# One projection phase for four quarters, an earlier start of each stage, and two engines' chunk code written out

## The chip, the cores and the metric

The kernel runs on one core of a Trainium2 chip. The metric is device time in microseconds (us) of one execution; the median of three runs is what counts. In all texts PE is TensorE, PEld its weight loads, ACT is ScalarE, DVE is VectorE, POOL is GpSimd and SP is SyncE, which here only issues transfers. SPq and ACTq are transfers issued by SP and ACT.

## The reference

Rows x (8192 x 512, float32) are normalised. One branch is a gated delta rule over 16 heads of 32, the other a projection in quantised 8-bit floats; both are added to x. Cut to what matters:

```python
xn = _layernorm(x, axis=-1)
q, k, v = silu(xn @ Wq), silu(xn @ Wk), silu(xn @ Wv)
log_f = log_sigmoid(xn @ Wf1 @ Wf2); gamma = -sigmoid(xn @ Wg)
k = l2norm(k); a = k * gamma[..., None]          # by heads
def step(S, inp):                                # 8192 steps, state 32 x 32 a head
    S1 = S + at[..., :, None] * einsum('bhk,bhkv->bhv', kt, S)[..., None, :]
    S2 = exp(gft)[..., None] * S1
    S3 = S2 + at[..., :, None] * einsum('bhk,bhkv->bhv', kt, S2)[..., None, :] + kt[..., :, None] * vt[..., None, :]
    return S3, einsum('bhk,bhkv->bhv', qt, S3)
out = stack([z, z, o], axis=2).reshape(B, 3 * N, H, HD)[:, -N:]   # z is zero
out = layernorm(out * sigmoid(xn @ Wo1 @ Wo2)) * ln_w @ Wout
y = (fp8(xn / s_in) @ fp8(kernel / s_k)) * (s_in * s_k) + bias
return x + out + y
```

Only the last third of the rows keeps outputs o, so q is needed only for the last half of the rows, quarters 2 and 3.

## The kernel before, in words

The rows are worked in four quarters of 2048 (`NQ`), each in four blocks of 512 (`NB`, `BT`). The program is a row of phases; between two of them all transfers land, the semaphores are cleared, all engines meet at a barrier, and POOL gives every new semaphore a count of one.

**project** runs twice, first for quarters 0 and 1 (tiles named `p_`), then for quarters 2 and 3 with `Wq` (tiles `pq_`). Its SP issues all weights, the scales `scal` and then the first rows of x; DVE waits for all loads (L478), makes constants, quantises the kernel of the 8-bit branch (L487 to L491) and only then takes statistics of the first block (L500). A block goes: statistics, normalised rows on DVE (L521), transposes on PE (L609) read by ACT into `xnT` (L400), small products, decay gate z (L539), k, v and q products, the 8-bit product (L637) scaled by ACT into `yb` (L455), sums on POOL (L372, L373), and stores. ACT's, DVE's and SP's first quarter of a phase stands in a `Fori` of one turn and the second behind it; PE has one `Fori` over both quarters.

**chunks** takes 16 items (a quarter and a group of four heads), each of eight pieces of 256 rows with 16 states. Item i is made while item i-1 is solved and item i-2 is carried through its states, so there are 18 passes of `body`. The items from `NOQ` = 8 on have q, the passes from 10 on also make outputs. PE, ACT and DVE stand in `run`: passes 0 and 1 straight, 2 to 6 a `Fori`, 7 straight, 8 and 9 a `Fori`, 10 to 14 a `Fori`, the rest straight. A state goes PE (L1231) to ACT (L953) and back. Behind the last piece of an item, DVE puts transposed parts in place (L1207), and ACT the last (L1048); then the next item's first piece begins (DVE L1092, ACT L953, PE L1231). At the phase's start POOL sets nine tiles to zero and makes masks (L892 to L916), then DVE copies the zero state into `psP` (L1074, L1075) and gives SP its counts; only then SP loads the first `c_src` (L796). In item 0 ACT issues loads of `wout`, `lnw` and `wo2` (L1057 to L1061) at its third piece.

**finish** takes the kept rows in 11 pairs of blocks. SP loads the gate rows `g1` in two parts (96 KB, then 928 KB), outputs o and rows r. PE makes gates (L1508), ACT the sigmoid (L1414), DVE the product (L1455) and its variance (L1464), ACT the root (L1419, L1421), DVE the normalised rows (L1472 to L1480), PE two more products. ACT's order is gates(0), gates(1), root(0), and so on.

Of the kernel before, what the change touches and what calls it, by code (L numbers as in the profile page):

```python
# [10 lines left out]
P = 128  # L11
# [37 lines left out]
class Count:  # L49
# [56 lines left out]
def program(nc, x_d, Wq_d, Wk_d, Wv_d, Wf1_d, Wf2_d, Wg_d, Wo1_d, Wo2_d, lnw_d, Wout_d,  # L106
# [11 lines left out]
    with ExitStack() as top:  # L118
# [55 lines left out]
def project(nc, sems, ctx, consts, scratch, x_r, out_r, Wq_d, Wk_d, Wv_d, Wf1_d, Wf2_d, Wg_d, Wo1_d,  # L174
            kern_d, sin_d, sk_d, bias_d, has_q, q0, q1):

    tag = "pq" if has_q else "p"
# [11 lines left out]
    wq = sb("wq", [P, KD, D]) if has_q else None  # L189
# [18 lines left out]
    qt = sb("qt", [P, NG, BT]) if has_q else None  # L208
# [9 lines left out]
    JA = 4 + 1 + 4 + 4 + (4 if has_q else 0) + 4  # L218
# [3 lines left out]
    NLOAD = 12 if has_q else 11  # L222
    loaded = sem("weights_loaded")
# [3 lines left out]
    act_psum = Count(sem("act_psum_full"), JA)  # L227
    act_free = Count(sem("act_psum_free"), JA)
# [33 lines left out]
    turns = q1 - q0  # L262
# [10 lines left out]
    with nc.Block() as block:  # L273
        def store_block(sp, i, s):
            n = i * NB + s
            it = (i + q0) * NG
# [9 lines left out]
            sp.dma_start(scratch["g1"][:, bass.ds((i * NB + (q0 * NB + s)) * BT, BT)], g1).then_inc(stored_g, 16)  # L286
# [18 lines left out]
            row = (i * NB + (q0 * NB + s)) * BT  # L305
# [3 lines left out]
        def _(sp):  # L309
            for dst, src in ((wk[:], Wk_d), (wv[:], Wv_d), (wsm[:, :, 0:HD], Wf1_d), (wsm[:, :, HD:G0], Wo1_d),  # L310
                             (wsm[:, :, G0:G0 + H], Wg_d), (kraw[:], kern_d)) \
                    + (((wq[:], Wq_d),) if has_q else ()):
                sp.dma_start(dst, src.rearrange("(k p) n -> p k n", p=P)).then_inc(loaded, 16)
            sp.dma_start(wf2[:], Wf2_d).then_inc(loaded, 16)
            sp.dma_start(bias[:], bias_d.rearrange("(a n) -> a n", a=1).to_broadcast([P, D])).then_inc(loaded, 16)
            for c, s in ((0, sin_d), (1, sk_d)):
                sp.dma_start(scal[:, c:c + 1], s.rearrange("(a n) -> a n", a=1).to_broadcast([P, 1])).then_inc(loaded, 16)
            sp.dma_start(scal[:, 2:3], sin_d.rearrange("(a n) -> a n", a=1).to_broadcast([P, 1])).then_inc(loaded, 16)
            def load_block(i, s):
# [4 lines left out]
                row = (i * NB + (q0 * NB + s)) * BT  # L324
# [3 lines left out]
            def turn(i, last):  # L328
                for s in range(NB):
# [4 lines left out]
                    store_block(sp, i, s)  # L334

            load_block(0, 0)
            in_turns(sp, turn)
            sp.wait_ge(stored_y, 16 * turns * NB + 1)
            sp.wait_ge(stored_g, 16 * turns * NB + 1)
            for sm in (stored_k, stored_a, stored_v, stored_lf) + ((stored_q,) if has_q else ()):  # L340
                sp.wait_ge(sm, 16 * PB * turns * NB + 1)

        @block.gpsimd
        def _(pool):
            pool.sem_inc(yo_ready.sem, NT)
            with pool.Fori(0, turns) as i:
                for s in range(NB):
# [21 lines left out]
                    pool.wait_ge(stored_y, n * 16 + 1)  # L369
                    for j in range(NT):  # L370
# [6 lines left out]
        def _(act):  # L377
# [12 lines left out]
            def turn(i, last):  # L390
                for s in range(NB):
# [4 lines left out]

                    def take(out, func, done=None, scale=1.0, rows=P):
# [69 lines left out]
        def _(dve):  # L467
# [56 lines left out]
            def turn(i, last):  # L524
                for s in range(NB):
# [1035 lines left out]
```

## Time and profile before

| what | us |
|---|---|
| median of three runs | 4348.65 (4342.12 to 4349.02) |
| the profiled execution | 4342.98, its span 4341.3 |
| PE busy | 3607.5 (83%) |
| DVE busy | 2425.9 (56%) |
| ACT busy | 1869.7 (43%) |
| POOL busy | 648.1 (15%) |
| stages in the profiled execution: projection of quarters 0 and 1, of 2 and 3, chunks, finish | to about 503, to about 1120, to about 4170, to 4341 |

The busy shares are averages over four stages. PE is the busiest engine in each of the long stages, and is not busy at all for some tens of us where one phase ends and the next begins. A row of the timeline gives the start, the duration, the engine with its line and operation, and in brackets how long the engine had been idle and what ended that; "issue" there means that the engine waited for nothing that the profile shows.

### The profile page before, as it was taken

What the parts mean: (1) busy time and instruction counts of PE and PEld (TensorE: products, weight loads), DVE (VectorE), ACT (ScalarE), POOL (GpSimd) and SP (SyncE); (2) the same over time, 40 slices, a digit from 0 to 9 for tenths busy, and PEclk for the clock granted to TensorE, in tenths of its full rate; (3) what the DMA queues carried; (4) which work ended last, traced back from release to release, by engine and by line L of the source; (5) the groups of instructions that cost most, each with busy time, mean ns of one, the idle gap of its engine ahead of it and who ended that gap; (6) DMA issues with size and microseconds to landing.
All of it is one profiled execution on the core that took longest, in us unless ns stands there. A gap on an engine that the chain in (4) does not pass through costs nothing. (4 is left out here: it accounts for less than half of the span.)

```text
span 4341.3 us, 219423 instructions
## 1 busy us (share of the span) xinstructions
PE 3607.5 (83%) x96292; PEld 2609.7 (60%) x96308; DVE 2425.9 (56%) x4281; ACT 1869.7 (43%) x4641; POOL 648.1 (15%) x325
## 2 busy tenths in 40 slices
PE   5999489999235999999999999888888888877868
PEld 2444134444135877877778778776676677766633
DVE  3555443543487765755757667576685776740014
ACT  3666254554223343343343443454454444533334
POOL 3666444645300000000000000000000000000000
PEclk9899789999555555555555555798898998976768
DMA  2333422332343533434435444455464554522223
GB/s 77 115 114 111 146 71 89 120 108 100 122 144 120 173 133 129 173 131 155 152 125 175 136 144 158 151 182 163 148 199 153 189 168 156 183 91 79 79 78 99
DMA packets 338393, 579.62 MB, mean 134 GB/s; under 512 B 95555, under 2 KB 181487, under 8 KB 338085
## 3 DMA queue, kind: packets, MB, share of 16 engines
q1 hardware_dynamic: 333321, 569.85, 39.9%
q10 hardware_dynamic: 4796, 6.71, 0.4%
q8 instruction: 97, 1.59, 0.1%
q14 instruction: 179, 1.47, 0.1%
HBM read 274.12 MB, written 268.79 MB: 125 GB/s over the span
## 5 line engine op out<-in xcount | busy, mean ns | idle before, releaser
L1231 PE MATMUL c_psP<-c_scur,c_mb 64*32 64x32 f32 (+1 forms) x24832 | 936.1, 216 | 230.9 <-ACT c_scur L953 149.9
L953 ACT ACTIVATE c_scur<-c_psP 128x64 f32<-128x64 f32 x2047 | 453.9, 222 | 1374.5 <-PE c_psP L1231 1339.1
L1231 PEld LDWEIGHTS c_psP<-c_scur,c_mb 64*32 64x32 f32 (+1 forms) x24832 | 682.0, 121 | 374.0 <-issue 270.7
L1251 PE MATMUL c_psD<-c_lqx,c_rr 32*32 32x32 f32 (+1 forms) x16384 | 510.6, 233 | 187.1 <-DVEq L1136 174.8
L1284 PEld LDWEIGHTS c_psM<-c_ysb,c_ld 32*64 32x64 f32 x16384 | 479.4, 185 | 131.4 <-issue 69.1
L1251 PEld LDWEIGHTS c_psD<-c_lqx,c_rr 32*32 32x32 f32 x16384 | 390.9, 131 | 241.1 <-issue 199.4
L1284 PE MATMUL c_psM<-c_ysb,c_ld 32*64 32x32 f32 (+1 forms) x16384 | 524.5, 266 | 0.0
L1251 PE MATMUL c_psC<-c_lqx,c_r 32*32 32x16 f32 (+1 forms) x16384 | 472.8, 203 | 27.0 <-issue 26.9
L933 POOL COPY c_save<-c_save 128x64 f32<-128x64 f32 x34 | 11.6, 342 | 2945.5 <-ACTq L960 2942.7
L1251 PEld LDWEIGHTS c_psC<-c_lqx,c_r 32*32 32x32 f32 x16384 | 424.1, 137 | 29.1 <-issue 29.0
L785 DVE TENSOR_TENSOR c_tmp<-c_tl 128x120 f32<-128x120 f32 (+14 forms) x480 | 408.2, 850 | 56.2 <-DVE c_rec L1155 42.1
L787 DVE TENSOR_TENSOR c_tl<-c_tl,c_tmp 128x120 f32<-128x120 f32 (+14 forms) x480 | 408.5, 851 | 16.6
L1264 PE MATMUL c_psY<-c_rc,c_tt 32*32 32x32 f32 (+1 forms) x16384 | 301.2, 230 | 40.0 <-DMA c_rc<-rec_scr 25.4
L1279 PE MATMUL c_psM<-c_gq,c_eye 32*64 32x256 f32 (+1 forms) x2048 | 282.4, 633 | 19.8 <-issue 11.8
L1125 DVE TENSOR_TENSOR c_rr<-c_src,c_en 128x512 f32<-128x512 f32 x128 | 89.1, 696 | 373.9 <-PE c_psC L1251 359.2
L1264 PEld LDWEIGHTS c_psY<-c_rc,c_tt 32*32 32x32 f32 x16384 | 249.2, 133 | 69.9 <-issue 52.2
L1455 DVE TENSOR_TENSOR f_o<-f_o,f_gate 128x1024 f32<-128x1024 f32 x11 | 13.4, 1219 | 321.7 <-ACT f_gate L1414 321.7
L998 ACT ACTIVATE c_mb<-c_psM 128x512 f32<-128x512 f32 (+1 forms) x256 | 180.1, 703 | 26.6 <-PE c_psM L1284 22.8
L949 ACT ACTIVATE c_osb<-c_psP 128x256 f32<-128x256 f32 x260 | 99.9, 384 | 152.3 <-PE c_psP L1231 150.4
L1207 DVE COPY_PREDICATED c_tl<-c_lmask,c_psC 128x256 f32<-128x256 uint32 x32 | 14.9, 466 | 210.3 <-ACT c_ttr L1039 208.0
L562 DVE TENSOR_SCALAR pq_kss<-pq_psD 128x512 f32<-128x512 f32 x32 | 22.1, 692 | 196.3 <-PE pq_psD L631 195.6
L615 PE MATMUL pq_psA<-pq_xnT,pq_wk 128*128 128x512 f32 x256 | 120.4, 631 | 0.0
(263 smaller groups left out, 5476.1 us busy)
## 6 DMA issues: line engine op xcount, KB each, us to landing
lv_scr<-c_lv SPq DMA_DIRECT2D x128, 512.0 KB, 5.8
c_ld<-lv_scr SPq DMA_DIRECT2D x128, 512.0 KB, 3.7
rec_scr<-c_rec SPq DMA_DIRECT2D x128, 384.0 KB, 4.0
c_rc<-rec_scr SPq DMA_DIRECT2D x128, 384.0 KB, 3.7
c_src<-src_scr SPq DMA_DIRECT2D x64, 656.0 KB, 6.3
c_src<-src_scr SPq DMA_DIRECT2D x64, 528.0 KB, 5.7
c_tt<-c_ttr SPq DMA_DIRECT2D x128, 256.0 KB, 2.7
gq_scr<-c_gq SPq DMA_DIRECT2D x64, 384.0 KB, 7.4
```

The source lines that it names most:

```text
L615: last = nc.tensor.matmul(ps[0:rows, :], w(kd), xnT[:, b, kd, :], start=(kd == 0), stop=(kd == KD - 1))
L785: ch.link(eng.tensor_tensor(t, col, row, ALU.mult))
L787: ch.link(eng.tensor_tensor(acc, acc, t, ALU.add))
L949: done = act.activation(osb[:, b, k - OB + 1:k + 1].rearrange("p u x -> p (u x)"), psP[:, 2 * HD:(OB + 1) * 2 * HD], ACT.Copy)
L953: act.activation(scur[:, (k + 1) % 2], psP[:, 0:2 * HD], ACT.Copy).then_inc(s_done, 1)
L998: act.activation(mb[:, us, :, 0:yw].rearrange("p u h x -> p h u x"), psM[:].rearrange("p (h x) -> p h x", h=2)[:, :, 0:RB * yw].rearrange( ...
L1125: dve.tensor_tensor(rr[0][:].rearrange("p u (c s m) -> p (u c) s m", c=2, m=2), kk, nn, ALU.mult)
L1231: last = nc.tensor.matmul(psP[side.start:side.start + w, y:y + HD], mb[side, k, h // 2, m0:m0 + w], scur[side, k % 2, h // 2 * HD:(h // 2 ...
L1251: last = nc.tensor.matmul(ps[r, o:o + n], rr[k][r, u], lqx[r, u, x:x + n], start=True, stop=True)
L1264: last = nc.tensor.matmul(psY[r, o:o + yw], tt[r, u], rc2[r, u * RWQ:u * RWQ + yw], start=True, stop=True)
L1279: nc.tensor.matmul(psM[side, x:x + RB * yw], eye[r], gq2[r, half * RB * yw:(half + 1) * RB * yw], start=True, stop=False)
L1284: last = nc.tensor.matmul(psM[side, x:x + yw], ld2[r, half * RB + u], ysb[r, half, u * yw:(u + 1) * yw], start=False, stop=(u == RB - 1))
```

## The change

There are four parts. First, `project` runs once, for four quarters, with one set of tiles (`p_`). Quarters 0 and 1 (no q) stand in a `Fori` of two turns on all engines; behind it ACT, DVE and SP have a `Fori` of one turn and a straight quarter, PE a `Fori` of two turns. SP issues the first rows of x before all else, then the scales, then weights, each with its own semaphore; DVE makes constants before it waits, and quantises the kernel behind the first normalised rows. Second, in chunks POOL makes only `eye` first, DVE itself sets the four tiles that its first piece writes in part, and the rest of POOL's tiles is waited for later (`late`); the state's first copy moves to the end of item 0. Third, ACT and DVE have all 18 passes of the chunk code written out (`run_written_out`); PE and POOL keep their loops. Fourth, ACT loads all of `g1` (four transfers of 256 KB) in item 0, behind `wo2`; finish has no load of it, and ACT there makes the root of pair 0 before the gates of pair 1.

```diff
-        for has_q, q0, q1 in ((False, 0, 2), (True, 2, NQ)):
-            phase(project, ..., bias_d, has_q, q0, q1)
+        phase(project, consts, scratch, x_r, out_r, Wq_d, Wk_d, Wv_d, Wf1_d, Wf2_d, Wg_d, Wo1_d,
+              kern_d, sin_d, sk_d, bias_d)
...
     def in_turns(eng, turn):
-        with eng.Fori(0, turns - 1) as i:
-            turn(i, False)
-        turn(turns - 1, True)
+        with eng.Fori(0, Q0) as i:
+            turn(i, False, False)
+        with eng.Fori(Q0, turns - 1) as i:
+            turn(i, True, False)
+        turn(turns - 1, True, True)
...
+            with pe.Fori(0, Q0) as i:
+                turn(i, False)
+            with pe.Fori(Q0, turns) as i:
+                turn(i, True)
...
-            for t in (lqx, rr[1], vm, tl, rec, mb, ysb, scur, eye):
+            link(pool.memset(eye[:], 0.0))
...
+            pool.sem_inc(setup, 1)
+            for t in (tl, mb, ysb, scur):
                 link(pool.memset(t[:], 0.0))
...
+                for q in range(NQ):
+                    act.dma_start(weights["g1"][:, q * QT:(q + 1) * QT], scratch["g1"][:, q * QT:(q + 1) * QT]).then_inc(weights_in, 16)
...
-            dve.tensor_copy(psP[:, 0:2 * HD], scur[:, 0]).then_inc(states_made, 1)
-            dve.memset(psP[:, 2 * HD:512], 0.0).then_inc(states_made, 1)
-            dve.wait_ge(states_made, 2 + 1)
+            for t in (lqx, rr[1], vm, rec):
+                dve.memset(t[:], 0.0).then_inc(states_made, 1)
+            dve.wait_ge(states_made, 4 + 1)
...
+    def run_written_out(body, last):
+        for i in range(ITEMS + 2):
+            make = i < ITEMS
+            body(i, i >= NOQ, make, 1 <= i <= ITEMS, i >= 2, i >= NOQ + 2, i + 1 >= NOQ if i + 1 < ITEMS else None)
+        last()
...
             gates(0)
-            gates(1)
             for j in range(PAIRS):
                 rsqrt(j)
+                if j == 0:
+                    gates(1)
                 turned(j)
```

SP at the start of the first projection phase, before; `p_wk` and `p_wv` are weights, `p_kraw` the 8-bit branch's kernel, `p_scal` the scales, `p_x` the rows:

```order
L313 DMA p_wk<-in_L_attn_Wk 128x4x512
L313 DMA p_wv<-in_L_attn_Wv 128x4x512
L313 DMA p_wsm<-in_L_attn_Wf 128x4x32
L313 DMA p_wsm<-in_L_attn_Wo 128x4x32
L313 DMA p_wsm<-in_L_attn_Wg 128x4x16
L313 DMA p_kraw<-in_L_ffn_kernel 128x4x512
L314 DMA p_wf<-in_L_attn_Wf 32x512
L315 DMA p_bias<-in_L_ffn_bias 128x512
L317 DMA p_scal<-in_L_ffn_input_scale 128x1
L317 DMA p_scal<-in_L_ffn_kernel_scale 128x1
L318 DMA p_scal<-in_L_ffn_input_scale 128x1
L325 DMA p_x<-in_L_attn_x 128x4x512 [waits p_rows_ready]
```

The same place now:

```order
L331 DMA p_x<-in_L_attn_x 128x4x512 [waits p_rows_ready]
L344 DMA p_scal<-in_L_ffn_input_scale 128x1
L344 DMA p_scal<-in_L_ffn_kernel_scale 128x1
L345 DMA p_scal<-in_L_ffn_input_scale 128x1
L323 DMA p_wsm<-in_L_attn_Wf 128x4x32
L323 DMA p_wsm<-in_L_attn_Wo 128x4x32
L323 DMA p_wsm<-in_L_attn_Wg 128x4x16
L349 DMA p_wf<-in_L_attn_Wf 32x512
L323 DMA p_kraw<-in_L_ffn_kernel 128x4x512
L323 DMA p_wk<-in_L_attn_Wk 128x4x512
L323 DMA p_wv<-in_L_attn_Wv 128x4x512
```

The rows of x moved from the twelfth place to the first, and the two large weights behind the small ones.

DVE at the start of chunks, before (the names that a wait carries are those of the counters' first users, and tell nothing here):

```order
L1074 COPY c_psP<-c_scur 128x64 [waits p_stored_k]
L1075 MEMSET c_psP 128x448
L1092 TENSOR_TENSOR c_dm<-c_src 128x288 [waits p_stored_rows,p_xnT_ready,p_act_psum_free]
L1093 TENSOR_TENSOR c_he<-c_src 128x288
L1092 TENSOR_TENSOR c_dm<-c_src 128x288 [waits p_stored_q,p_xnT_ready,p_dve_psum_full]
```

The same place now:

```order
L1126 MEMSET c_lqx 128x1152
L1126 MEMSET c_r 128x512
L1126 MEMSET c_vm 128x1024
L1126 MEMSET c_rec 128x1536
L1151 TENSOR_TENSOR c_dm<-c_src 128x288 [waits p_a_ready,p_act_psum_free,p_bias_in,p_silu_k_ready]
```

The copy into `psP`, which waited for all of POOL's tiles, is gone from here (it stands behind the last piece of item 0), and four memsets that POOL did come in its place.

ACT at the start of finish, before:

```order
L1414 ACT_TABLE_LOAD
L1414 ACTIVATE f_gate<-f_psG 128x1024 [waits p_var_ready] x2
L1419 ACT_TABLE_LOAD
L1419 ACTIVATE f_lnv<-f_ve 128x2 [waits p_xnT_ready]
L1421 ACT_TABLE_LOAD
L1421 ACTIVATE f_rs<-f_lnv 128x2 [waits p_v_scaled]
L1427 ACTIVATE f_ynT<-f_psY 128x1024 [waits p_k_squared]
```

The same place now:

```order
L1470 ACT_TABLE_LOAD
L1470 ACTIVATE f_gate<-f_psG 128x1024 [waits p_x_in0]
L1475 ACT_TABLE_LOAD
L1475 ACTIVATE f_lnv<-f_ve 128x2 [waits p_kern_ready]
L1477 ACT_TABLE_LOAD
L1477 ACTIVATE f_rs<-f_lnv 128x2 [waits p_act_psum_full]
L1470 ACT_TABLE_LOAD
L1470 ACTIVATE f_gate<-f_psG 128x1024 [waits p_x_in0]
```

The second gate moved behind the root of the first pair; a table load moved with it.

## Rows read from the trace of the kernel before

**Rows 1.** Timeline, first 60 us: start us, duration us, engine line operation [idle, releaser].

```profile
8.65 0.45 SPq L313 DMA_DIRECT2D p_wk<-in_L_attn_Wk  x1
18.66 0.96 SPq L325 DMA_DIRECT2D p_x<-in_L_attn_x  x2
23.94 0.06 DVE L478 MEMSET p_nscale<- 128x1 f32 x1 [23.94 <-DMA p_scal<-in_L_ffn_input_scale]
28.23 1.29 DVE L487 TENSOR_SCALAR p_vq<-p_kraw,p_rsc 128x2048 f32<-128x2048 bf16 x1
36.83 2.47 DVE L500 BATCH_NORM_STATS2 p_st<-p_x 128x6 f32<-128x512 f32 x4
47.27 0.60 ACT L400 ACTIVATE p_xnT<-p_psA 128x512 f32<-128x512 f32 x1 [4.09 <-PE p_psA L609]
55.91 1.48 DVE L539 TENSOR_SCALAR p_z<-p_psD 128x512 f32<-128x512 f32 x2 [9.99 <-PE p_psD L623]
```

**Rows 2.** Transfers issued in those 60 us: count, KB each, median us to landing.

```profile
p_x<-in_L_attn_x SPq DMA_DIRECT2D x2, 1024.0 KB, 9.0
p_wk<-in_L_attn_Wk SPq DMA_DIRECT2D x1, 1024.0 KB, 5.5
```

**Rows 3.** Timeline, ACT where the projection phases meet, then inside the second.

```profile
483.31 3.08 ACT L455 ACTIVATE p_yb<-p_psA,p_osc 128x512 bf16<-128x512 f32 x4
552.66 0.60 ACT L400 ACTIVATE pq_xnT<-pq_psA 128x512 f32<-128x512 f32 x1 [4.09 <-PE pq_psA L609]
...
1033.25 3.10 ACT L455 ACTIVATE pq_yb<-pq_psA,pq_osc 128x512 bf16<-128x512 f32 x4
1036.52 2.06 ACT L400 ACTIVATE pq_xnT<-pq_psA 128x512 f32<-128x512 f32 x4 [0.18 <-ACT pq_yb L455]
```

**Rows 4.** Timeline where one chunk item ends: passes 2 to 3, 6 to 7, 10 to 11.

```profile
1541.38 0.46 DVE L1092 TENSOR_TENSOR c_dm<-c_src 128x288 f32<-128x288 f32 x1 [4.85 <-issue]
1542.35 0.22 ACT L953 ACTIVATE c_scur<-c_psP 128x64 f32<-128x64 f32 x1 [4.20 <-issue]
...
2232.81 0.22 ACT L953 ACTIVATE c_scur<-c_psP 128x64 f32<-128x64 f32 x1 [1.14 <-PE c_psP L1231]
...
2945.33 0.64 PE L1231 MATMUL c_psP<-c_scur,c_mb 64*32 64x32 f32 x16 [6.23 <-issue]
```

**Rows 5.** Timeline at the start of chunks, POOL, DVE and SP.

```profile
1130.23 1.06 POOL L892 MEMSET c_lqx<- 128x1152 f32 x1 [10.79 <-POOLq L90]
1141.44 4.55 POOL L895 TENSOR_SCALAR_AFFINE_SELECT c_tl<-c_tl 128x4096 f32<-128x4096 f32 x1
1152.94 0.23 DVE L1074 COPY c_psP<-c_scur 128x64 f32<-128x64 f32 x1 [35.69 <-POOLq L917]
1154.94 13.32 SPq L796 DMA_DIRECT2D c_src<-src_scr  x4
```

**Rows 6.** Timeline, one DVE operation with POOL idle, then with POOL busy.

```profile
567.44 0.68 DVE L544 SCALAR_TENSOR_TENSOR pq_small<-pq_small,pq_bg 16x512 f32<-16x512 f32 x1
...
1051.95 1.89 DVE L544 SCALAR_TENSOR_TENSOR pq_small<-pq_small,pq_bg 16x512 f32<-16x512 f32 x1 [0.16 <-DVE pq_z L539]
```

**Rows 7.** Windows of passes 6, 7, 10: length, busy us (count) by engine, PEclk, DMA share, GB/s.

```profile
2054.00:2227.00 173.00, 160.19 (x5329) 137.44 (x5328) 109.91 (x197) 69.13 (x221) 1.07 (x3) 0.54 0.42 147
2227.00:2400.00 173.00, 160.07 (x5328) 137.40 (x5326) 109.81 (x196) 67.91 (x221) 1.14 (x3) 0.54 0.43 149
2764.00:2936.00 172.00, 149.15 (x6354) 123.23 (x6353) 123.17 (x245) 85.04 (x269) 0.96 (x3) 0.90 0.54 172
```

**Rows 8.** Timeline, ACT's last weight loads in item 0.

```profile
1189.11 2.70 ACTq L1061 DMA_DIRECT2D w_wo<-in_L_attn_Wo  x4
```

**Rows 9.** Timeline at the start of finish.

```profile
4179.93 1.02 ACT L1414 ACTIVATE f_gate<-f_psG 128x1024 f32<-128x1024 f32 x1 [4.68 <-PE f_psG L1508]
...
4192.19 1.02 ACT L1414 ACTIVATE f_gate<-f_psG 128x1024 f32<-128x1024 f32 x1 [11.23 <-PE f_psG L1508]
4196.28 0.16 DVE L1472 TENSOR_TENSOR f_nt<-f_rs 128x2 f32<-128x2 f32 x1 [12.06 <-ACT f_rs L1421]
```

More of the change, by code:

```diff
@@ L56, in at, with __init__ @@
         return n * self.per + c
+class Jobs:
+    def __init__(self, sem, per, more, first):
+        self.sem, self.per, self.more, self.first = sem, per, more, first
+    def at(self, n, c, q):
+        return n * (self.per + self.more) + (c - self.more * self.first) if q else n * self.per + c
 class Chain:
@@ L221, in project @@
     assert BT % PT == 0
-    NLOAD = 12 if has_q else 11
-    loaded = sem("weights_loaded")
+    assert NB * JA % 4 == 0 and JQ % 4 == 0
+    scales_in, kern_in, small_in, wk_in, wv_in, wq_in, bias_in = (sem(f"{m}_in") for m in ("scales", "kernel", "small_weights", "wk", "wv", "wq", "bias"))
     x_in = [sem(f"x_in{b}") for b in range(2)]
@@ L309, in _, with weights @@
         def _(sp):
[L310 to L318, printed above, removed]
+            def weights(dst, src, arrived):
+                sp.dma_start(dst, src.rearrange("(k p) n -> p k n", p=P)).then_inc(arrived, 16)
             def load_block(i, s):
@@ L388, in rsqrt, with turn @@
                 ch.end()
-            def turn(i, last):
+            def turn(i, has_q, last):
+                J = JA + (JQ if has_q else 0)
                 for s in range(NB):
@@ L522, in rows, with turn @@
                                       ALU.subtract, ALU.mult).then_inc(xn_ready.sem, 1)
-            def turn(i, last):
+            def turn(i, has_q, last):
                 for s in range(NB):
@@ L586, in _, with turn @@
         def _(pe):
-            pe.wait_ge(loaded, NLOAD * 16 + 1)
-            pe.wait_ge(kern_ready, 1 + 1)
-            with pe.Fori(0, turns) as i:
+            def turn(i, has_q):
+                J = JA + (JQ if has_q else 0)
                 for s in range(NB):
@@ L731, in chunks @@
     states_made = sem("states_made")
-    setup, pool_setup = sem("setup"), sem("pool_setup")
+    setup, pool_setup = sem("eye_ready"), sem("pool_setup")
+    late = sem("operands_set")
     weights_in, weights_made = sem("weights_in"), sem("weights_made")
@@ L1236, in body @@
                 yw = RWQ if out_q else HD
+                if isinstance(i, int) and i == 1:
+                    pe.wait_ge(late, 2 + 1)
                 if solve or out:
@@ L1347, in finish @@
     ident = consts["ident"]
-    wout, wo2 = weights["wout"], weights["wo2"]
+    wout, wo2, g1 = (weights[m] for m in ("wout", "wo2", "g1"))
     OBUF = 3
@@ L1380, in _ @@
         def _(sp):
-            def load_g1(b, first, last):
-                sp.dma_start(g1[:, first:last], scratch["g1"][:, first:last]).then_inc(g1_in[b], 16)
             def load_o(j):
```

149 lines of the change are left out of this document (88 added, 61 removed).

## The prediction, made before the changed kernel ran

> **What bounds the kernel now.** I read the table of stages first, then the timeline at each seam between stages, then windows of single passes. Inside a stage PE is the bound: a pass of the chunk stage lasts 173 us, of which PE is busy 160 [rows 7], so DVE and ACT have room there. At the seams nobody is: the first transposed rows come at 47.27 [rows 1]; between the last `yb` of the first projection phase and the first `xnT` of the second lie 69.35 us (483.31 to 552.66), where the same step inside a phase takes 3.27 (1033.25 to 1036.52) [rows 3]; the chunk stage begins with DVE idle for 35.69 us behind POOL [rows 5]; and finish with DVE idle for 12.06 behind ACT, which was idle for 11.23 [rows 9]. Inside the chunk stage, where a loop of passes turns, ACT and DVE stand for 4.20 and 4.85 us on "issue" [rows 4]. The reader is to see a list of holes on the path, each with its own price; the change touches nearly all of them, and leaves PE's work alone.
>
> **The change part by part.** The sum is made against the profiled execution, 4342.98 us, which lies 5.67 under the median 4348.65.
>
> *Start of the program.* x was issued at 18.66, as the last load, behind a row that began with `wk` at 8.65 [rows 1]. It now goes first, ten us earlier. It also lands in an emptier queue: x took 9.0 us to landing with all weights ahead of it, `wk` of the same size 5.5 as the first of the row [rows 2], so x lands between 14.2 and 17.7; I take 15.8, nearer to the first. DVE began at 23.94 and spent 28.23 to 36.83 on quantising the kernel before it took statistics at 36.83 [rows 1]; both go from there. Statistics to first `xnT` was 10.44 us (36.83 to 47.27), so `xnT` comes at 26.2: **-21 us** (-19 to -22.7). The five quantising operations (8.6 us) now stand behind DVE's normalised rows. DVE then waited 9.99 us for z's product, at 55.91 [rows 1], 8.64 behind the first `xnT`. So the product is due at 34.8, and if the quantising begins a little ahead of `xnT` it ends at about 33.5: hidden, with one to two us to spare; what overshoots is on the path. The weights are issued within the next ten us and are wanted only behind `xnT`.
>
> *One phase instead of two.* The seam of 69.35 us becomes one ordinary step from block to block. In the eighth block ACT had no root to make for a next one and now has, so I take about one us more than 3.27, an estimate: 69.35 - 4.2 = **-65 us** (-63 to -67). Nothing can cover the seam, as PE, ACT, DVE and SP all wait in it.
>
> *A loop that turns.* In exchange ACT, DVE and SP now turn a loop between quarters 0 and 1, where their code stood straight before. No turn of that loop is in the trace; the nearest rows are ACT's 4.20 and DVE's 4.85 at a turn in chunks [rows 4], and at a turn between blocks z is waited for by ACT and PE. Both engines stand at the same time, so the price is from 0 to 5.5, and I take 4. Each wait of ACT and DVE in quarters 0 and 1 now takes its number from a register. A looped pass of the chunk stage is about as long as a straight one (passes 6 and 7, below), so eight blocks cost little: 2, from 0 to 4. Together **+6 us** (0 to +10).
>
> *Chunk setup in two parts.* POOL began at 1130.23, DVE could copy at 1152.94, and SP issued `c_src` at 1154.94, 2.0 us behind [rows 5]. Now DVE sets four tiles, 4224 elements a row; at POOL's 1.06 us for 1152 [rows 5] that is 3.9 us, and SP follows at 1130.23 + 3.9 + 2.0 = 1136.1: -18.8. Against this stands that POOL now works beside DVE's first piece. One DVE operation took 0.68 us with POOL idle and 1.89 beside a POOL cast [rows 6], and POOL's select over `c_tl` alone runs 4.55 [rows 5]; so DVE may lose from nothing to 7 us. I take 1.5, as most of DVE's first work waits for data anyway. **-17.5 us** (-12 to -20). What was put off (`late`, the state's first copy) is wanted behind the eighth piece of item 0, and POOL's whole setup took 22.7 us (1130.23 to 1152.94 [rows 5]): hidden behind eight pieces of DVE's work, and nothing. The Trainium skill speaks against this part: Advanced Engine Details and Errata, section "VectorE Performance Modes", says that VectorE's second SBUF port is shared with GpSimd and that the two block each other. [rows 6] agree with that in kind (0.68 against 1.89 us); if DVE lost all of the time in which POOL works there, this part would give about -12 instead of -17.5.
>
> *ACT and DVE written out in chunks.* At a turn of the loop ACT stands 4.20 us before the first state is read, at a straight boundary 1.14 [rows 4]. PE's second product waits for that read, so a turn costs up to 3.1 us; PE has one product ahead, so I take 2.4. There are five such turns (2 to 3, 3 to 4, 4 to 5, 5 to 6, 8 to 9): -12. At the four turns 10 to 14 PE itself stands 6.23 us on issue [rows 4]. PE's loop stays, so these give nothing. Registers that need no arithmetic in some forty pieces: -4. **-16 us** (0 to -20). The lower end is not idle talk: pass 7 has always been straight, and it takes PE as long as the looped pass 6 (160.07 and 160.19 busy in 173 us) [rows 7]; in a stage bound by PE a hole of ACT's may be made up within the piece. The Trainium skill, Runtime: NRT & Kernel Launch, section "Instruction fetch mechanics", says that straight code is fetched ahead and that a taken branch to a place outside the window has to fetch before it goes on. [rows 4] agree (4.20 at a turn, 1.14 without one), and by it the whole difference at five turns, about 15 us, would come back.
>
> *Gate rows early.* ACT issued its last four loads of item 0 in 2.70 us [rows 8], and its next exponents stand behind them. Four more, at that rate, hold ACT for 2.7 us on the chain of item 0; if DVE still has work then, less; larger ones may take longer, or collide with `c_src`: **+2.5 us** (+1.6 to +5).
>
> *Finish.* The second gate, which needs the larger part of `g1`, came at 4192.19, and ACT stood before it for 11.23 us; DVE went on at 4196.28, 12.06 us after its variance, so that was ready at 4184.22 [rows 9]. Now ACT takes the root of pair 0 as soon as that is there: from the gate's end at 4193.21 to DVE at 4196.28 it took 3.07 us for two table loads and two short operations, and one load can go ahead of the wait, so some 1.8 us, to 4186.0, which is 10.3 earlier. The first gate waited 4.68 us [rows 9] for PE, which waited for the first 96 KB; without that load it comes up to 2 earlier, by estimate. The gates of pair 1 come behind, in time for DVE. What is late next is the loading of o and ACT's usual round for each pair, as before. **-12 us** (-8 to -13).
>
> **The sum.** -21 - 65 + 6 - 17.5 - 16 + 2.5 - 12 = -123. On the profiled execution that is 4342.98 - 123 = 4220; on the median 4348.65 - 123 = 4225.7. I predict **4226 us**, a ratio of 0.972. All terms at their worst: -19 - 63 + 10 - 12 + 0 + 5 - 8 = -87, or 4262; all at their best: -22.7 - 67 + 0 - 20 - 20 + 1.6 - 13 = -141, or 4208.
>
> **The rivals.**
>
> A. *Written-out code gives nothing.* PE is busy 160 of 173 us and pass 7 is no shorter than pass 6 [rows 7], so the holes of [rows 4] are not on the path. For it: just these two windows. Against it: PE's second product follows ACT's first read in each turn. Time: 4226 + 16 = 4242.
>
> B. *PE's loop of passes 2 to 6 pays as that of 10 to 14 does.* PE's program moves by a few instructions, and the stall of 6.23 us is on PE there [rows 4], while at 2 to 3 it was ACT and DVE that stood. If the loop then falls otherwise on what is held near the engine, each of five turns costs about 5 more, in place of the gain: 4226 + 16 + 25 = 4267. For it: two loops of the same kind show the two behaviours. Against it: the loop's length is unchanged.
>
> C. *PE gets its higher clock in passes 2 to 9.* There the granted clock is 0.54, which is nearly the lower of the two levels (1.2 GHz), and 0.90 in pass 10, with PE busy 160 and 149 us [rows 7]. Pass 10 does 6354 products in 172 us where pass 6 does 5329 in 173; at that pace a pass would take 144, 29 less. Two passes tipped would give 4168, all eight under 4000. For it: holes vanish and the work ahead of a pass is ordered otherwise. Against it: pass 7, with ACT and DVE straight, has 0.54 like the others.
>
> D. *The setup does not come apart.* SP's first load still has to wait, as POOL holds DVE until its select is over at about 1146 (1141.44 + 4.55 [rows 5]): the part gives -7 instead of -17.5, and the time is 4236.
>
> E, **on the other side.** *Straight code has to be fetched, and on the path.* 18 passes of ACT and DVE are read once each, so that every piece brings new instructions to both engines. If a fetch holds them for t us at each of the 128 pieces, all that the change gives elsewhere (107 us) is lost at t = 0.84, and at the 4.20 of a turn [rows 4] the kernel would be 4348.65 - 107 + 538 = 4779. For it: turns show that a fetch can cost that. Against it: at the straight boundary from pass 6 to 7 ACT stands 1.14 us, and for PE, not for issue.
>
> **How the numbers follow.** The forecast has 0.50, A 0.27, D 0.08, B 0.08, C 0.04, E 0.03. The range reaches from 4200, a little under the best of all terms, to 4258, near the worst of all; it holds the forecast, A and D and leaves out B, C and E, some 0.15, and tails of the others, some 0.05. A measurement of this kernel can tell about 0.2% (9 us) from no change. Only E, and no other case, ends above 4340: faster 0.96, same 0.01, slower 0.03.
>
> **What would show it.** Start: first `xnT` at 26 and z's operation not later than 36. Seam: no stretch over 10 us without PE anywhere between 30 and the end of the projection, and the step from the eighth `yb` to the ninth `xnT` at 4 to 5. Loop: one hole of about 4 us on "issue" on DVE or ACT after the fourth block. Chunks: first `c_src` issued about 6 us after POOL's first row; no "issue" row over 1 us on ACT or DVE in any pass; passes 2 to 6 and 8 at about 171 instead of 173.3; granted clock in them still 0.54. Finish: DVE's first L1472 operation (now on another line) some 10 us after the phase's first ACT row. I am wrong if passes stay at 173 (A), if PE shows issue stalls at passes 3 to 6 (B), if the clock of passes 2 to 9 moves (C), if DVE's first operations in chunks end with POOL's (D), or if "issue" stands before ACT's rows inside passes (E).

## The result and the profile after

The changed kernel takes 4217.22 us in the median of four runs (4212.38 to 4222.79), the kernel before 4345.39 in the median of four (4333.75 to 4349.02): a ratio of 0.971, with a 95% interval of 0.9687 to 0.9733. Forecast were 4226 us and 0.972. Of the profiled execution the span is 4214.0, 127.3 under the 4341.3 of before. These 127.3 us were found by setting the same events of both traces side by side:

| stretch, from event to event | forecast | measured |
|---|---|---|
| start of the span to the first `xnT` | -21 | -20.4 |
| from there to the first block's store | 0 | +3.9 |
| seven steps from store to store, quarters 0 and 1 | +6 | +5.9 |
| the seam, eighth to ninth store | -65 | -64.5 |
| seven more steps, quarters 2 and 3 | 0 | +1.4 |
| last store to the first `c_src` | -18.8 | -20.3 |
| from there to the end of item 0 (POOL beside DVE, gate rows) | +1.3 and +2.5 | +7.0 |
| pass 1 | 0 | 0.0 |
| passes 2 to 9 | -16 | -17.3 |
| passes 10 to 15 | 0 | -10.6 |
| passes 16 and 17, to finish | 0 | -0.5 |
| finish | -12 | -11.9 |

The page of the changed kernel shows what stayed: PE's busy time is what it was (3607.5 us before), in a shorter span, and PE's clock has the same course.

```profile
span 4214.0 us, 216207 instructions
PE 3610.1 (86%) x96308; PEld 2605.0 (62%) x96308; DVE 2421.8 (57%) x4273; ACT 1859.4 (44%) x4641; POOL 648.3 (15%) x321
PEclk9999989998555555555555555898898999976668
```

The timeline of the changed kernel at its start answers to [rows 1], and at the place where the phases met to [rows 3] (start, duration, engine, line, operation, idle before and what ended it):

```profile
9.20 0.44 SPq L331 DMA_DIRECT2D p_x<-in_L_attn_x  x1
16.47 2.47 DVE L518 BATCH_NORM_STATS2 p_st<-p_x 128x6 f32<-128x512 f32 x4
25.48 1.28 DVE L603 TENSOR_SCALAR p_vq<-p_kraw,p_rsc 128x2048 f32<-128x2048 bf16 x1
26.85 0.60 ACT L426 ACTIVATE p_xnT<-p_psA 128x512 f32<-128x512 f32 x1 [4.03 <-PE p_psA L634]
31.65 2.29 DVE L607 TENSOR_TENSOR p_kq<-p_vq,p_cq 128x2048 bf16<-128x2048 f32 x1
35.75 0.69 DVE L557 TENSOR_SCALAR p_z<-p_psD 128x512 f32<-128x512 f32 x1 [1.81 <-PE p_psD L650]
...
253.29 2.06 ACT L426 ACTIVATE p_xnT<-p_psA 128x512 f32<-128x512 f32 x4 [2.77 <-issue]
...
472.59 0.67 ACT L481 ACTIVATE p_yb<-p_psA,p_osc 128x512 bf16<-128x512 f32 x1
476.11 2.06 ACT L426 ACTIVATE p_xnT<-p_psA 128x512 f32<-128x512 f32 x4 [0.37 <-ACT p_yb L481]
```

Quantising lies where it was put, 25.48 to 33.94, and DVE still waited 1.81 us for z's product, which is the margin that the forecast gave. The one turn of the new loop is the 2.77 us at 253.29. The seam of 69.35 us is now 3.52 (472.59 to 476.11).

The start of chunks in the changed kernel, answering to [rows 5]:

```profile
1056.55 1.02 DVE L1126 MEMSET c_lqx<- 128x1152 f32 x1 [13.01 <-PEq L100]
1060.96 18.22 SPq L840 DMA_DIRECT2D c_src<-src_scr  x4
1064.83 4.55 POOL L945 TENSOR_SCALAR_AFFINE_SELECT c_tl<-c_tl 128x4096 f32<-128x4096 f32 x1
1064.89 4.79 DVE L1151 TENSOR_TENSOR c_dm<-c_src 128x288 f32<-128x288 f32 x1 [4.09 <-DMA c_src<-src_scr]
1070.53 0.46 DVE L1151 TENSOR_TENSOR c_dm<-c_src 128x288 f32<-128x288 f32 x1 [0.22 <-DVE c_he L1152]
1104.77 0.44 ACT L1018 ACTIVATE c_en<-c_dm 128x288 f32<-128x288 f32 x1 [9.94 <-issue]
1106.24 0.69 DVE L1184 TENSOR_TENSOR c_rr<-c_src,c_en 128x512 f32<-128x512 f32 x1 [3.00 <-ACT c_he L1021]
```

DVE's first operation on data took 4.79 us where its like takes 0.46, and it ends with POOL's select (1069.68 and 1069.38). Further down ACT stands 9.94 us while it issues sixteen loads, and DVE 3.00 behind it.

The end of a pass in the changed kernel (3 to 4, then PE at 10 to 11), answering to [rows 4], and the start of finish, answering to [rows 9]:

```profile
1619.72 0.45 DVE L1151 TENSOR_TENSOR c_dm<-c_src 128x288 f32<-128x288 f32 x1
1622.35 0.22 ACT L1001 ACTIVATE c_scur<-c_psP 128x64 f32<-128x64 f32 x1 [1.25 <-PE c_psP L1292]
1625.49 0.42 PE L1292 MATMUL c_psP<-c_scur,c_mb 64*32 64x32 f32 x8 [0.72 <-ACT c_scur L1001]
...
2835.29 0.64 PE L1292 MATMUL c_psP<-c_scur,c_mb 64*32 64x32 f32 x16 [6.18 <-issue]
...
4068.54 0.16 DVE L1529 TENSOR_TENSOR f_nt<-f_rs 128x2 f32<-128x2 f32 x1 [1.78 <-ACT f_rs L1477]
4069.82 1.02 ACT L1470 ACTIVATE f_gate<-f_psG 128x1024 f32<-128x1024 f32 x1
4080.32 0.16 DVE L1529 TENSOR_TENSOR f_nt<-f_rs 128x2 f32<-128x2 f32 x1 [6.22 <-ACT f_rs L1477]
```

DVE and ACT no longer stand on issue, PE does as before, and in finish DVE waits 1.78 us for the root instead of 12.06.

### The profile page after: what moved, and what is told of

It is laid out like the page before. It is cut to its first block and busy times, and to the rows that moved or that the text cites. A ratio compares the mean times of both kernels' runs of the same rounds, so it can differ in the third digit from the quotient of the medians.

```text
span 4214.0 us, 216207 instructions
## 1 busy us (share of the span) xinstructions
PE 3610.1 (86%) x96308; PEld 2605.0 (62%) x96308; DVE 2421.8 (57%) x4273; ACT 1859.4 (44%) x4641; POOL 648.3 (15%) x321
## 5 line engine op out<-in xcount | busy, mean ns | idle before, releaser
L1347 PEld LDWEIGHTS c_psM<-c_ysb,c_ld 32*64 32x64 f32 x16384 | 477.8, 185 | 131.5 <-issue 69.9
L1314 PE MATMUL c_psC<-c_lqx,c_r 32*32 32x16 f32 (+1 forms) x16384 | 470.7, 203 | 11.9 <-issue 11.9
L640 PE MATMUL p_psA<-p_xnT,p_wk 128*128 128x512 f32 x512 | 244.3, 639 | 0.0
L640 PE MATMUL p_psA<-p_xnT,p_wv 128*128 128x512 f32 x512 | 228.7, 606 | 14.4 <-ACT p_kr L426 14.1
L580 DVE TENSOR_SCALAR p_kss<-p_psD 128x512 f32<-128x512 f32 x64 | 44.3, 692 | 285.4 <-PE p_psD L660 284.7
L640 PEld LDWEIGHTS p_psA<-p_xnT,p_wk 128*128 128x128 f32 x512 | 103.4, 205 | 143.5 <-issue 143.5
```

What stands on the lines that cost most here:

```text
L580: dve.tensor_scalar(kss[:, g, :], bank()[:], NORM_EPS ** 2, None, ALU.max).then_inc(dve_free.sem, 1)
L640: last = nc.tensor.matmul(ps[0:rows, :], w(kd), xnT[:, b, kd, :], start=(kd == 0), stop=(kd == KD - 1))
L1314: last = nc.tensor.matmul(ps[r, o:o + n], rr[k][r, u], lqx[r, u, x:x + n], start=True, stop=True)
L1347: last = nc.tensor.matmul(psM[side, x:x + yw], ld2[r, half * RB + u], ysb[r, half, u * yw:(u + 1) * yw], start=False, stop=(u == RB - 1))
```

## The experiments

Names with "before" are the kernel before with one part of the change; the others are the changed kernel with one edit. Lengths of passes are taken from ACT's first operation behind an item (its line in before is L1048) to the next such.

**Projection alone.** The kernel before with `project` as changed:

```diff
-        for has_q, q0, q1 in ((False, 0, 2), (True, 2, NQ)):
-            phase(project, ..., has_q, q0, q1)
+        phase(project, ..., bias_d)
```

> The kernel before with the projection alone as changed: one phase for four quarters, x first, kernel quantised behind the first rows. By the prediction's terms: -21 for the start, -65 for the seam, +6 for the loop, 4345 - 80 = 4265. By the changed kernel's trace, where the last store of the projection comes 73.7 us earlier: 4271. If the saved time is given back in the chunk stage: over 4280.

4264.58 us (ratio 0.9815, 0.9796 to 0.9833): 82 faster than before. So two thirds of the whole gain are here, and nothing of it is given back later.

**Chunk code written out alone.** The kernel before with

```diff
-            run(act, body, last)
+            run_written_out(body, last)
...
-            run(dve, body, lambda: None)
+            run_written_out(body, lambda: None)
```

> The kernel before, with only ACT's and DVE's chunk code written out for 18 passes. In the changed kernel passes 3 to 6 and 9, each of which begins with a turn of the loop before, came out 2.4 to 4.4 us shorter (16.0 together), and passes 10 to 15 together 10.6 shorter, which I had not forecast. Theory 1 (the missing turns are the cause of both): passes 3 to 6 and 9 are 14 to 18 us shorter than before and passes 10 to 15 some 8 to 13, the kernel some 22 to 30 us faster (ratio 0.993 to 0.995). Theory 2 (only the first is of the turns; passes 10 to 15 gained from something else in the change, for instance another place in time of PE's clock): 16 us faster (0.996), passes 10 to 15 within 3 us of before. Theory 3 (rival A of the prediction, holes of ACT and DVE are not on the path): within 5 us of before.

4323.73 us, 0.9952 (0.9934 to 0.9971). In its trace passes 2 to 9 take 1387.5 us, 16.2 less than the 1403.7 of before; passes 10 to 15 take 1041.3, where before has 1038.6. Theory 3 falls. The gain in passes 10 to 15 that theory 1 asks for doesn't show in their length here. PE is idle for 7.5 us less in them, though (146.5 against 154.0), and busy for 10.2 us more; the rows are with the account of these passes below.

**Back into loops.** The changed kernel with `run` for ACT and DVE:

```diff
-            run_written_out(body, last)
+            run(act, body, last)
...
-            run_written_out(body, lambda: None)
+            run(dve, body, lambda: None)
```

> The changed kernel with ACT's and DVE's chunk code back in the loops of before; all else as changed. Theory 1 (the turns cost 16 us at passes 2 to 6 and 8, and 10 at passes 10 to 15): about 26 us slower than the changed kernel, 4243, with passes 3 to 6 at 173.1 to 173.7. Theory 2 (only 16 us are of the turns): 4233, passes 10 to 15 as in the changed kernel, 1028 us together. Theory 3: 4217, no difference.

4239.99 us, 0.9747 (0.9726 to 0.9768). Passes 2 to 9 take 1404.8, that is 18.4 more than in the changed kernel, and passes 3 to 6 take 173.3 to 173.8. Passes 10 to 15 take 1038.5.

**Only ACT written out, only DVE written out.** Each with one of the two edits above.

> The changed kernel with DVE's chunk code back in loops, ACT's written out. If ACT's stall alone sets PE back at a turn, as the prediction had it: passes 3 to 6 stay at 170.1 to 171.1, pass 9 at 177, and the kernel is within 4 us of the changed one at 4217, less whatever passes 10 to 15 owe to DVE (up to 10). If DVE's stall of 3.7 to 5.6 us is the one that counts: passes 3 to 6 go back to 173.3, 4233 or more. If both count in equal parts: passes at about 171.8.

> The changed kernel with ACT's chunk code back in loops, DVE's written out: the other half of the run in which only ACT was written out. There passes 3 to 5 took 172.1 to 173.0, where both in loops take 173.3 to 173.8 and both written out 170.1 to 171.1, and PE still waited 2.4 to 3.0 us for ACT's state read behind the turn. Theory 1 (both engines stand at the same time and either stall is enough, since ACT's exponents in that piece wait for DVE's c_dm): DVE alone gives as little or less, passes 3 to 6 at 172.5 to 173.7, and PE's wait of 2.4 us stays; kernel 4230 to 4240. Theory 2 (DVE's stall is most of the cost, 2.3 of 3 us): passes at 170.9 to 171.6, kernel about 4221.

ACT alone: 4230.12 us, 0.9734 (0.9715 to 0.9754), passes 2 to 9 take 1399.9. DVE alone: 4230.88, 0.9739 (0.9722 to 0.9755), 1404.4. So DVE alone gives nothing in these passes, ACT alone 4.9 of 18.4, and both 18.4. (The whole times of the two lie between the changed kernel and the loops, since other stretches of them vary by more than 10 us.) Behind the turn 3 to 4 the timelines show why. With ACT alone written out:

```profile
1617.24 0.22 ACT L1001 ACTIVATE c_scur<-c_psP 128x64 f32<-128x64 f32 x1 [1.25 <-PE c_psP L1292]
1618.88 0.46 DVE L1151 TENSOR_TENSOR c_dm<-c_src 128x288 f32<-128x288 f32 x1 [4.51 <-issue]
1619.80 0.44 ACT L1018 ACTIVATE c_en<-c_dm 128x288 f32<-128x288 f32 x1 [1.32 <-DVEq L1153]
1621.80 0.42 PE L1292 MATMUL c_psP<-c_scur,c_mb 64*32 64x32 f32 x8 [2.35 <-ACT c_scur L1001]
```

With DVE alone written out:

```profile
1621.25 0.22 ACT L1001 ACTIVATE c_scur<-c_psP 128x64 f32<-128x64 f32 x1 [4.00 <-issue]
1621.62 0.43 PE L1292 MATMUL c_psP<-c_scur,c_mb 64*32 64x32 f32 x8 [2.38 <-ACT c_scur L1001]
```

Free of its own stall, ACT reads two states and then has its exponents next, whose `c_dm` DVE has not made; the third state stands behind them, and PE waits 2.35 us for it. With DVE free PE waits 2.38 for the first read. So ACT's stall alone costs the whole price, and DVE's alone about three quarters of it.

**The ones of c_tl by a memset.** POOL's select over 4096 elements becomes a memset of the diagonal:

```diff
-            link(pool.affine_select(out=tl[:], in_=tl[:], compare_op=ALU.not_equal, fill=1.0, base=0,
-                                    pattern=[[0, HG], [1, MI], [-1, MI]], channel_multiplier=0))
+            link(pool.memset(tl[:].rearrange("p h a b -> p h (a b)")[:, :, 0:MI * MI:MI + 1], 1.0))
```

> The changed kernel, but POOL writes the ones of c_tl by a memset of the diagonal (128 elements a row) instead of a select over 4096. In the changed kernel DVE's first operation of the chunk stage took 4.79 us, from 1064.89, just where POOL's select of 4.55 us ran (1064.83 to 1069.38), and elsewhere the same operation takes 0.46. If POOL's select holds DVE: DVE's first operation takes 0.46 to 0.8 us, item 0 is 4 us shorter from the first c_src issue to the first transposes (81.3 to about 77), and the kernel gains about 4 us (4213). If that operation was slow for another reason (late data, first use of its code): still over 4 us, and no gain.

The place in its timeline:

```profile
1054.98 1.31 SPq L840 DMA_DIRECT2D c_src<-src_scr  x3
1058.74 0.32 POOL L945 MEMSET c_tl<- 128x128 f32 x1
1059.13 0.46 DVE L1150 TENSOR_TENSOR c_dm<-c_src 128x288 f32<-128x288 f32 x1 [4.32 <-DMA c_src<-src_scr]
```

The operation takes 0.46 us, and from the first `c_src` to the end of item 0 it is 83.8 us instead of 87.6. POOL's select is what held DVE. The whole, 4211.91 us (0.9695, 0.9674 to 0.9717), lies on the expected side, but its interval overlaps that of the changed kernel.

**Projection written out for ACT, DVE and SP.**

```diff
-        with eng.Fori(0, Q0) as i:
-            turn(i, False, False)
-        with eng.Fori(Q0, turns - 1) as i:
-            turn(i, True, False)
-        turn(turns - 1, True, True)
+        for i in range(turns):
+            turn(i, i >= Q0, i == turns - 1)
```

> The changed kernel with all four quarters of the projection phase written out for ACT, DVE and SP (PE and POOL keep their loops). In the changed kernel the first seven steps from block to block take 393.1 us, where the like of them took 332.4 for six before; ACT stands 2.77 us on issue at the turn from quarter 0 to 1, steps in quarters 0 and 1 are some 0.2 longer than before, and two of seven are 57.0 instead of 55.1. Theory 1 (the loop and its registers): the 2.77 disappear, the ordinary step goes from 55.33 back to 55.14, the phase gains 4 to 6 us. Theory 2 (most of it is where the lower clock of PE falls in a block, which has nothing to do with the loop): the gain is 3 us at most and steps of 57 remain.

4211.64 us, 0.9699 (0.9679 to 0.9719), not to be told from the changed kernel by whole times. The step at the turn goes from 57.9 us to 55.3; in the traced kernels that have the changed projection with its loop it is 57.9 to 58.05. Steps near 57 remain (two of seven), so theory 2: the turn costs 2.6, and its registers at most 0.2 a step.

**PE's passes 10 to 14 written out.**

```diff
-            run(pe, body, last)
+            ...
+            for i in range(NOQ + 2, ITEMS - 1):
+                body(i, True, True, True, True, True, True)
+            ...
```

> The changed kernel with PE's passes 10 to 14 written out too (the loops of PE for passes 2 to 6 and 8 to 9 stay). At these four turns PE stands 5.8 to 6.4 us on issue. If the turn is the cause and straight code is fetched ahead: these go to about 1.2 us, 20 us gained at most, and the kernel comes to about 4198. If straight code that PE has not run before brings stalls of its own (pass 7 and pass 15, which are straight, show issue waits of 1 to 4 us inside): half of it or less, 4207 to 4217.

4177.25 us, 0.9618 (0.9605 to 0.9631): 40 us under the changed kernel, twice the most that I had expected. Windows of passes 11 and 14 (length, busy us by engine, PEclk, DMA share, GB/s), in the changed kernel:

```profile
2827.94:3000.82 172.88, 148.65 (x6355) 123.33 (x6354) 122.90 (x245) 84.38 (x269) 1.17 (x3) 0.89 0.54 172
3352.41:3525.86 173.45, 147.44 (x6353) 122.03 (x6352) 123.08 (x245) 84.19 (x269) 0.71 (x3) 0.90 0.54 171
```

With PE's passes written out, first the row of PE that answers to 2835.29 above, then the windows of the same two passes:

```profile
2834.91 0.43 PE L1292 MATMUL c_psP<-c_scur,c_mb 64*32 64x32 f32 x16 [1.17 <-ACT c_tl L1098]
```

```profile
2832.58:2999.61 167.03, 146.19 (x6355) 120.93 (x6354) 122.98 (x245) 84.03 (x269) 1.18 (x3) 0.93 0.55 177
3325.71:3486.46 160.75, 140.06 (x6353) 116.17 (x6352) 122.96 (x245) 83.89 (x269) 1.15 (x3) 0.97 0.58 184
```

The stall of 6.18 us at the turn is 1.17, and that is a wait for ACT. All issue waits of PE in a pass go from some 13 us (passes 11 to 14, 11.8 to 13.8) to 5 (4.7 to 5.8), but part of this is waited for elsewhere: in pass 14 they fall by 9.2 us, and PE's waits for ACT and for transfers grow by 3.3. Of the 12.7 us by which pass 14 is shorter, 5.3 are idle time of PE (26.0 to 20.7, length less busy time) and 7.4 are busy time with the same number of products (147.44 to 140.06): that part goes with the granted clock, which is 0.97 there instead of 0.90. Hole and clock changed together in this run; that the hole is what lets the clock fall is not shown, and the last run below speaks against it as the only cause.

**Weights loaded by SP.** Two of the sixteen loads behind each piece of item 0, on SP's queue:

```diff
-                    if isinstance(i, int) and i == 0 and p == 2:
-                        load_weights()
...
+                    if isinstance(i, int) and i == 0:
+                        load_weights(p)
```

> The changed kernel with the loads of wout, lnw, wo2 and g1 issued by SP, two behind each of the first item's eight pieces, instead of sixteen in a row by ACT. In the changed kernel ACT stood 9.94 us on issue there and DVE then waited 3.00 us for its exponents (0.83 before, with twelve loads). If the issues on ACT's queue are what DVE waits for: DVE waits 0.2 to 0.3 there, item 0 is 2.8 us shorter, the kernel 4214. If the traffic itself is what delays it (c_src for the eighth piece waits 4.48): no gain, or that wait grows.

DVE no longer waits for ACT there, and c_src to the end of item 0 is 83.9 us instead of 87.6; a little more than expected. The whole, 4214.86 us (0.9704, 0.969 to 0.9717), can't be told from the changed kernel.

**Gate rows back in finish.** The loads of `g1` as before, 96 KB and 928 KB on SP in finish, the new order of ACT kept:

```diff
-                for q in range(NQ):
-                    act.dma_start(weights["g1"][:, q * QT:(q + 1) * QT], ...)
...
+            load_g1(0, 0, 6 * P)
             load_o(0)
             load_o(1)
             load_r(0)
+            load_g1(1, 6 * P, T)
```

> The changed kernel with g1 loaded in finish by SP in two parts, as before (96 KB first, 928 KB behind o and r), and not by ACT in item 0; the order root of pair 0 before gates of pair 1 stays. If the early load is what gave the 12 us of finish: the gates of pair 1 come some 14 to 18 us behind the phase's start again, pair 1 is late by about 8 to 10 us, and item 0 is about 2 us shorter; kernel 4223 to 4226. If the order of root and gates alone gave most of it: the end of finish moves by 3 us at most, and the kernel is at 4215 to 4219.

```profile
4054.57 1.28 ACT L1472 ACT_TABLE_LOAD   x1 [6.14 <-PEq L100]
4066.66 0.16 DVE L1531 TENSOR_TENSOR f_nt<-f_rs 128x2 f32<-128x2 f32 x1 [1.78 <-ACT f_rs L1479]
4072.18 1.02 ACT L1472 ACTIVATE f_gate<-f_psG 128x1024 f32<-128x1024 f32 x1 [4.25 <-PE f_psG L1567]
4081.87 0.16 DVE L1531 TENSOR_TENSOR f_nt<-f_rs 128x2 f32<-128x2 f32 x1 [5.42 <-ACT f_rs L1479]
```

From ACT's first row in finish to the end of the span it is 157.7 us (4054.57 to 4212.3), in the changed kernel 155.4, before 167.3. By these ends the order of root and gates gives 9.6 of the 11.9, and the early load 2.3; but finish takes 151.9 to 155.6 us in the traces that have the early load, so its part lies anywhere from 2.1 to 5.8. Item 0 is 3.2 us shorter without it (84.4 against 87.6). As the early load stands in the change, no gain from it is shown. Whole: 4219.98 us, 0.9719 (0.9703 to 0.9735).

**All four edits, and all of PE written out.** The first has the memset, the projection written out, PE's passes 10 to 14 written out and the weights on SP; the second has for PE

```diff
-            run(pe, body, last)
+            run_written_out(body, last)
```

> All four edits together: diagonal by memset, projection written out for ACT, DVE and SP, PE's passes 10 to 14 written out, weights loaded by SP. If the parts add, by the larger of their theories: 4 + 5 + 20 + 2.8 = 32 us under the changed kernel, 4185; by the smaller ones, 4 + 2 + 5 + 0 = 11, 4206. It would be under the changed kernel in either case. If an earlier start moves PE's clock against the work, up to 5 us either way.

> The kernel with all four edits (4170.62 in its run), and PE's passes 2 to 6 and 8 to 9 written out as well, so that no engine but POOL has a loop in the chunk stage. PE showed no issue wait over 0.7 us at the turns 2 to 3, 3 to 4, 4 to 5, 5 to 6, 8 to 9. Theory 1 (that loop costs PE nothing): within 5 us of 4171, passes 3 to 6 still 170 to 171. Theory 2 (straight code that PE has not run yet brings issue waits of its own, 1 to 2.5 us a pass, as in passes 7 and 10 to 14): 5 to 15 us slower. Theory 3 (register arithmetic of the loop costs something in each piece): passes 1 to 3 us shorter, 10 to 20 us faster.

4170.62 us (0.9607, 0.958 to 0.9634) and 4175.55 (0.9614, 0.9595 to 0.9632). The first is the fastest kernel of the study by its median, but its interval overlaps that of PE's passes alone. Item 0 in its trace is 80.0 us from the first `c_src`, where the memset and SP's loads had given 3.8 and 3.7: those add up. All of PE in straight code brings nothing more: passes 2 to 5 take 172.1 to 173.2 against 170.4 to 174.0, with issue waits of 2.5 to 5.0 a pass where the loop had 2.5 to 5.2; passes 7 and 8 come out 4 us shorter each; and passes 10 to 15, whose code the second edit leaves as it was, come out 13 us longer together (995.3 against 982.2). Windows of passes 11 to 15 (as above) in the changed kernel, with PE's passes 10 to 14 written out, and with all of PE written out:

```profile
2827.94:3689.82 861.88, 736.54 (x31763) 610.40 (x31762) 614.04 (x1218) 419.84 (x1340) 4.55 (x15) 0.90 0.53 171
2832.58:3646.53 813.95, 709.70 (x31763) 588.28 (x31762) 614.14 (x1218) 418.50 (x1340) 5.89 (x15) 0.96 0.56 181
2814.36:3646.26 831.90, 730.63 (x31762) 605.47 (x31762) 613.65 (x1218) 419.46 (x1340) 5.05 (x15) 0.92 0.55 177
```

PE is idle for 125.3, 104.2 and 101.3 us in them. The last has the least idle time, and yet its granted clock is 0.92 where the second has 0.96, and PE is busy for 20.9 us more. So fewer holes alone don't give the higher clock.

## Why the prediction was right, and where its steps missed

*Start.* As forecast: -20.4 for -21, statistics at 16.47 for 15.8, and quantising hidden with 1.8 us to spare. The next stretch, to the first block's store, was forecast at nothing and lost 3.9. PE is idle no longer there than before (4.3 us, before 4.6), but it is busy for 67.0 us instead of 62.7, at a granted clock of 0.88 instead of 0.95. Two kernels with the changed projection take 67.7 and 67.8 us there, at 0.95, where before took 67.3; the other ten, in three of which it is written out, take 69.9 to 71.4. So the loss goes with where in the block PE's lower clock falls; whether the change makes it fall there more often, these runs don't tell.

*Seam and loop.* -64.5 for -65. The loop came out at +5.9 for +6, but by another sum than mine: the turn is 2.6 instead of 4, registers give next to nothing, and the rest are two steps of 57.0 instead of one, which move about from kernel to kernel. In the traces with the same looped projection, the last store lies anywhere from 1034.63 to 1046.49.

*Setup in two parts.* This is the term that was mis-sized: I took 1.5 us for POOL beside DVE, and a single operation lost 4.3. My bound of seven held it. (The prediction's -18.8 and 1.5 make -17.3; its -17.5 leaves 1.3, as in the table.) What I had not looked at is that POOL's select would begin at the very moment when the first data come (1064.83 and 1064.89). The rival D, in which SP's load too has to wait, fell: it was issued 4.4 us behind DVE's first memset. The sign that I had given for it, that DVE's first operation ends with POOL's, came all the same, so it was no sign of D. The rule from the Trainium skill that the prediction gave has a condition: Advanced Engine Details and Errata, "Miscellaneous Facts", says that GpSimd shares a read and a write interface with VectorE and is in conflict with VectorE instructions in a 2-port mode or with two SBUF inputs. L1151 subtracts two parts of `c_src`, both in SBUF, and the run with the memset agrees: 4.79 us with the select, 0.46 without.

*Written-out code.* -17.3 for -16 in passes 2 to 9, and the five passes behind a turn (3 to 6 and 9) gave 16.0 of it, so rival A fell. The place was right in the sum, though the sign that I gave named passes 2 and 8, which begin behind no turn and stayed at 173.4 and 180.2 us. The size came out right by two misses that cancel: a turn gave 3.2 us where I took 2.4, so the whole stall came back, and of the four us for registers passes 2 and 8, looped before and behind no turn, show 0.9 and 0.3. The step that failed is the reason: I had ACT's stall alone set PE back, with DVE having room. The runs with one engine showed that ACT's stall costs all of it, but DVE's by itself costs three quarters too, so that had only ACT been written out, three quarters of this term would have been missing. And what spoke for A, that the straight pass 7 is no shorter than the looped pass 6, has another ground: in pass 6 of the kernel before PE waits 7.3 us for ACT and 2.3 on issue, in pass 7 5.3 and 5.6. The hole of the turn is gone there, and waits of PE's own straight code stand in its place.

*Passes 10 to 15.* Forecast nothing, measured -10.6. Windows of the six passes (as above) in the kernel before, with ACT and DVE back in loops, in the changed kernel, and in the kernel before with its chunk code written out:

```profile
2766.03:3804.67 1038.64, 884.60 (x38114) 733.46 (x38113) 737.95 (x1462) 507.51 (x1610) 5.04 (x18) 0.90 0.53 170
2682.91:3721.43 1038.52, 886.17 (x38114) 734.38 (x38113) 737.81 (x1462) 508.36 (x1610) 4.52 (x18) 0.90 0.54 170
2661.78:3689.82 1028.04, 880.67 (x38115) 729.97 (x38114) 736.98 (x1462) 504.07 (x1609) 5.27 (x18) 0.91 0.54 172
2753.19:3794.45 1041.26, 894.79 (x38115) 741.89 (x38114) 737.36 (x1462) 503.72 (x1610) 4.71 (x18) 0.89 0.53 170
```

Their length alone says little: it is 1038.5 to 1041.3 us with ACT and DVE in loops, and 1028.0 to 1041.3 with both written out. But PE's idle time (length less busy) is 152.1 to 154.0 us in the three traces with both in loops, and 143.3 to 149.8 in the six with both written out and PE's loop kept, the kernel before with that edit alone among them (146.5). So some 6 us of the 10.6 go with the written-out code, nearly all of it in passes 11 to 14, behind turns for which I took nothing because PE stands there itself; by which wait is not shown. The rest is PE's busy time, 880.7 to 894.8 us in these nine traces, which goes with the granted clock (0.91 to 0.89) and not with the edits.

That the whole came out so close, -127.3 for -123, is in part luck: +3.9, +1.4 and +3.2 (POOL and gate rows) stand against -1.5, -1.3 and -10.6.

*Gate rows and finish.* +2.5 for the loads measured 3.2 by the run without them, and -12 measured -11.9. DVE's first operation behind the root comes 22.3 us after ACT's first row before, 12.1 with the new order alone and 10.0 with the early load too: 10.2 for the order, where I had 10.3, and 2.1 for the load, where I had up to 2. At the end of the kernel the load's part is not so well known (2.1 to 5.8), and against its 3.2 us in item 0 no gain is shown.

*Rivals B, C and E.* PE's loop of passes 2 to 6 stayed as it was (B), the granted clock in passes 2 to 9 stayed at 0.54 (C), and in the chunk stage no straight passage of ACT or DVE stood on issue for over 1 us, but for the loads before 1104.77 (E). The Trainium skill (Runtime: NRT & Kernel Launch, "Instruction fetch mechanics") has a taken branch to a place outside the window wait for a fetch, and straight code fetched ahead. With ACT, DVE and PE's turns 10 to 14 the runs agree in that the stall went with the turn (4.20 on issue to none, 6.18 on issue to 1.17 for ACT), and 16.0 us came back at five turns where the prediction had about 15 by that rule; that the stall is a fetch, no run here shows. With PE in straight code throughout, small issue waits remained, 1.9 to 7.1 us a pass.

## What to carry to other kernels

Price each seam by the same step inside a phase, and each hole by what stands second there: where two engines stall at once, freeing one of them gives little. Before a part of a setup is put off, see what its longest instruction will run beside, to the microsecond. And when the busiest engine stands at a loop's turn, try writing that loop out first: here it was worth twice its stall, and it was the part that the change left alone. A loop that turns without standing, like PE's of passes 2 to 6, gave nothing when it was written out.

## What was not expected of the hardware

A POOL select of 4.55 us held one small DVE operation for 4.79 us, where a POOL memset of 3.51 us beside DVE's own memsets had no such effect (they took 0.48, 0.91 and 1.34 us for 512, 1024 and 1536 elements, at the pace of the one before them, 1.02 us for 1152). And taking four stalls of about 6 us from PE shortened passes 11 to 15 from 861.9 us together to 814.0 in the traces, some 48, of which 21 are idle time and 27 are busy time at a higher clock; the granted clock rose from 0.89 in pass 11 and 0.90 in pass 14 to 0.93 and 0.97.
